# One-hot matrices of a graph-attention kernel: stored once and loaded again, or built in every edge stage

**Profiler page.** How to read it: one execution, slowest core, us unless ns; L and a number is a source line. 1 busy time by engine, 2 the same in 40 slices (tenths; PEclk the granted TensorE clock), 3 DMA queues, 4 the chain that set the end, 5 groups by cost and what they waited for, 6 DMA issues and landing times. The chain is left out here.

```text
span 3902.0 us, 61959 instructions
## 1 busy us (share of the span) xinstructions
PE 2627.4 (67%) x12204; PEld 2060.1 (53%) x12205; DVE 2283.3 (59%) x5735; ACT 1378.0 (35%) x3277; POOL 1719.9 (44%) x1649
## 2 busy tenths in 40 slices
PE   1367777665577677763799075777777773389994
PEld 0255555544355565553699043454444452389994
DVE  3457767666466676756422746788877857621112
ACT  0144444431244444421133015665565511123331
POOL 0077777740377777710254007655556500022221
PEclk9966777777776777785799587988888886589997
DMA  2155555520355555503366328666666500345555
GB/s 45 53 152 138 140 143 141 142 76 7 108 137 141 139 140 140 134 24 141 107 212 198 83 77 235 193 185 198 188 190 197 165 6 4 130 159 177 187 177 156
DMA packets 211055, 523.34 MB, mean 134 GB/s; under 512 B 67207, under 2 KB 104816, under 8 KB 202709
## 3 DMA queue, kind: packets, MB, share of 16 engines
q0 software_dynamic: 92928, 274.39, 26.6%
q1 hardware_dynamic: 117697, 246.85, 20.0%
q10 hardware_dynamic: 368, 1.46, 0.1%
HBM read 481.69 MB, written 40.86 MB: 134 GB/s over the span
## 5 line engine op out<-in xcount | busy, mean ns | idle before, releaser
L585 POOL DMA_INDIRECT e_rowbuf<-row_tab,e_idx x1380 | 1476.2, 1070 | 1075.5 <-DMA e_gates<-gate_tab 497.4
L123 PE MATMUL e_p_z<-e_rowbuf,e_hot 125*126 125x264 f32 (+2 forms) x2760 | 975.9, 500 | 32.6 <-DVE e_rowbuf L825 12.9
L123 PEld LDWEIGHTS e_p_z<-e_rowbuf,e_hot 125*126 125x126 f32 x2760 | 603.5, 239 | 273.6 <-ACT e_zb L647 145.0
L647 ACT ACTIVATE e_zb<-e_p_z 126x264 f32<-126x264 f32 (+2 forms) x1380 | 501.7, 389 | 551.1 <-PE e_p_z L123 519.2
L760 DVE TENSOR_TENSOR acc<-acc,e_zb 126x264 f32 (+1 forms) x920 | 389.3, 423 | 88.1 <-ACT e_zb L647 70.4
L825 DVE TENSOR_TENSOR e_rowbuf<-e_rowbuf 125x1280 f32<-125x1280 f32 x276 | 398.8, 1486 | 8.9 <-ACT e_rowbuf L618 8.9
L123 PE MATMUL e_p_q<-z,e_codet 125*125 x920 | 285.5, 472 | 108.1 <-issue 90.5
L1329 ACT ACTIVATE x_ht<-x_p_h,x_pack 128x128 f32<-128x128 f32 x704 | 201.2, 368 | 437.5 <-PE x_p_h L123 437.5
L123 PEld LDWEIGHTS x_p_h<-x_xt,x_pack 128*128 128x128 f32 x2816 | 337.4, 194 | 6.0
L710 PE MATMUL e_p_turn<-ident,e_sc 125*40 125x125 f32 (+2 forms) x138 | 46.7, 338 | 433.9 <-DVE e_sc L802 317.0
L123 PE MATMUL x_p_h<-x_xt,x_pack 128*128 128x128 f32 x2816 | 337.8, 277 | 0.0
(11 more groups left out here) (268 smaller groups left out, 2863.2 us busy)
## 6 DMA issues: line engine op xcount, KB each, us to landing
e_codet<-code_tab SPq DMA_DIRECT2D x138, 610.4 KB
x_pack<-in_pack SPq DMA_DIRECT2D x56, 1030.0 KB, 5.2
x_pack<-in_pack SPq DMA_DIRECT2D x64, 516.0 KB, 3.6
e_rowbuf<-row_tab,e_idx POOLq DMA_INDIRECT x1380, 4.8
x_got<-y_tab SPq DMA_DIRECT2D x20, 560.0 KB
x_w<-in_w SPq DMA_DIRECT2D x16, 512.0 KB, 9.6
x_w<-in_w SPq DMA_DIRECT2D x8, 1024.0 KB, 12.7
row_tab<-kv SPq DMA_DIRECT2D x26, 250.0 KB
```

What stands on the lines that cost most here:

```text
L123: return nc.tensor.matmul(*args, **kw)
L585: g.indirect_dma_start(out=rowbuf[k][:, q, 0:ATT[l]["ROW"]], out_offset=None, in_=row_tab[l], in_offset=bass.IndirectOffsetOnAxis(ap=idx[k ...
L647: a.activation(zb[k % KZ][:, q, :], p_z[q % NZ][:, 0:RW], ACT.Copy).then_inc(s_zb, 1)
```

**Starting point.**

- median of three runs: 3916.18 us (3904.4 to 3922.64)
- the profiled execution: 3903.82 us, span 3902.0 us
- busy share of the span: PE, DVE, ACT, POOL: 67%, 59%, 35%, 44%
- DMA: 523.34 MB, mean 134 GB/s
- L585 POOL, gathers: x1380, mean 1070 ns
- L751 DVE, `hot` in stages 0 and 1: x920, mean 298 ns by the page (268.5 us busy)
- L760 DVE, adding into `acc`, stages 0 and 1: x920, mean 423 ns
- L825 DVE, weighting the rows: x276, mean 1486 ns
- L600 ACT, first of two passes for `codet`: x138, mean 1333 ns
- L567 DMA, codes broadcast into `codet`: x138, 610.4 KB each

**Task.**

```python
def gat_layer(h, W, a_src, a_dst, src, dst, concat):     # edge stages 0 and 1
    hp = (h @ W.T).reshape(n, nh, nf)
    e = (hp[src] * a_src).sum(-1) + (hp[dst] * a_dst).sum(-1)
    e = jnp.where(e > 0, e, NEG_SLOPE * e)
    e_max = jax.ops.segment_max(e, dst, num_segments=n)
    ex = jnp.exp(e - e_max[dst])
    e_sum = jax.ops.segment_sum(ex, dst, num_segments=n)
    alpha = ex / (e_sum[dst] + 1e-16)
    out = jax.ops.segment_sum(hp[src] * alpha[..., None], dst, num_segments=n)
...
def _L1_gnn_ref(h, src, dst, W_qkv, b_qkv, W_out, b_out):  # edge stage 2
...
    score = jnp.einsum('ehd,ehd->eh', q[dst], k[src]) * SCALE
    mx = jax.ops.segment_max(score, dst, num_segments=n)
    ex = jnp.exp(score - mx[dst])
    denom = jax.ops.segment_sum(ex, dst, num_segments=n)
    attn = ex / denom[dst]
    msg = attn[:, :, None] * v[src]
    h_new = jax.ops.segment_sum(msg, dst, num_segments=n)
```

**Change tried.** Stage 0 builds both matrices as before and stores `hot` to a table in memory (630,000 bytes a batch). Stage 1 loads `hot`, still builds `codet`, and stores that (625,000 bytes a batch). Stage 2 loads both. All the new transfers are issued by SP, each in two parts of 112 and 13 rows; a batch is stored two batches after its loads were issued. Stages 1 and 2 have no comparisons for `hot`, stage 2 has no ScalarE pass for either. In stage 0 the comparison that writes a set of `hot` again waits for its store, in stage 1 the load of new codes for the store of `codet`. In stages 1 and 2 SP waits in addition for the last sum of the batch three before (`s_z`).

```diff
         v, a, g = nc.vector, nc.scalar, nc.gpsimd
+        hot_tab = nc.dram_tensor("hot_tab", (NB, W, G * (W + 1)), F32).ap()
+        codet_tab = nc.dram_tensor("codet_tab", (NB, W, G * W), F32).ap()
         gate_tab = nc.dram_tensor("gate_tab", (NP, W + 1), F32).ap()
         code_tab = nc.dram_tensor("code_tab", (NP, W), F32).ap()
         srcs_tab = nc.dram_tensor("srcs_tab", (NB, 128, G), I32).ap()
...
                         product(j, j % KP)
+        def split_rows(sp, out_of, in_of, signal):
+            for lo, hi in ((0, 112), (112, W)):
+                sp.dma_start(out_of(lo, hi), in_of(lo, hi)).then_inc(signal, 16)
         def edges(l, acc, scale):
             H, RW, dots = ATT[l]["H"], D + 2 * ATT[l]["H"], l == 2
...
                 s_rows = [gather_sem(f"{name}rows{k}") for k in range(K)]
                 s_far = sem(name + "far")
                 s_codet = sem(name + "codet")
-                s_miss = sem(name + "miss")
                 s_hot = sem(name + "hot")
+                s_hot_ld = [sem(f"{name}hot_ld{k}") for k in range(K)] if l > 0 else None
+                s_hot_st = [sem(f"{name}hot_st{k}") for k in range(K)] if l == 0 else None
+                s_codet_ld = [sem(f"{name}codet_ld{k}") for k in range(K)] if l == 2 else None
+                s_codet_st = [sem(f"{name}codet_st{k}") for k in range(K)] if l == 1 else None
                 s_q = sem(name + "q")
                 s_mul = sem(name + "mul")
                 s_red = sem(name + "red")
...
                 @block.sync
                 def _(sp):
-                    def load(n, k, r):
-                        sp.wait_ge(s_q, n * NG + NG)
-                        sp.dma_start(codet[k][:],
-                                     code_tab[bass.ds(n * G, G), :].rearrange("(o g) e -> o (g e)", o=1)
-                                     .to_broadcast([W, G * W])).then_inc(s_codes[k], 16)
+                    def tables(n, k):
                         sp.wait_ge(s_mx, n + 1)
                         sp.dma_start(idx[k][:], srcs_tab[bass.ds(n, 1)].rearrange("a p g -> (a p) g")
...
                                      gate_tab[bass.ds(n * G, G), :].unsqueeze(1)
                                      .to_broadcast([G, H, W + 1])).then_inc(s_ld[k], 16)
-                    over(sp, 0, NB, K, load)
+                    def codes(n, k):
+                        sp.dma_start(codet[k][:],
+                                     code_tab[bass.ds(n * G, G), :].rearrange("(o g) e -> o (g e)", o=1)
+                                     .to_broadcast([W, G * W])).then_inc(s_codes[k], 16)
+                    def load(n, k, r):
+                        if l == 1:
+                            tables(n, k)
+                            sp.wait_ge(s_codet_st[k], r * 32 + 32)
+                            codes(n, k)
+                        else:
+                            sp.wait_ge(s_q, n * NG + NG)
+                            if l == 0:
+                                codes(n, k)
+                            else:
+                                split_rows(sp, lambda lo, hi: codet[k][lo:hi, :],
+                                           lambda lo, hi: codet_tab[bass.ds(n, 1), lo:hi].rearrange("a p c -> (a p) c"),
+                                           s_codet_ld[k])
+                            tables(n, k)
+                        if l > 0:
+                            sp.wait_ge(s_z, n * G + G)
+                            split_rows(sp, lambda lo, hi: hot[k][lo:hi].rearrange("p g c -> p (g c)"),
+                                       lambda lo, hi: hot_tab[bass.ds(n, 1), lo:hi].rearrange("a p c -> (a p) c"),
+                                       s_hot_ld[k])
+                    def keep(n, k):
+                        if l == 0:
+                            sp.wait_ge(s_hot, n * G + G)
+                            split_rows(sp, lambda lo, hi: hot_tab[bass.ds(n, 1), lo:hi].rearrange("a p c -> (a p) c"),
+                                       lambda lo, hi: hot[k][lo:hi].rearrange("p g c -> p (g c)"), s_hot_st[k])
+                        if l == 1:
+                            sp.wait_ge(s_codet, n + 1)
+                            split_rows(sp, lambda lo, hi: codet_tab[bass.ds(n, 1), lo:hi].rearrange("a p c -> (a p) c"),
+                                       lambda lo, hi: codet[k][lo:hi], s_codet_st[k])
+                    def load_and_keep(n, k, r):
+                        load(n, k, r)
+                        keep(n - 2, (k - 2) % K)
+                    if l == 1:
+                        for k in range(K):
+                            sp.sem_inc(s_codet_st[k], 32)
+                    load(0, 0, 0)
+                    load(1, 1, 0)
+                    over(sp, 2, NB, K, load_and_keep)
+                    for n in (NB - 2, NB - 1):
+                        keep(n, n % K)
+                    for k in range(K):
+                        if l == 0:
+                            sp.wait_ge(s_hot_st[k], 32 * len(range(k, NB, K)))
+                        if l == 1:
+                            sp.wait_ge(s_codet_st[k], 32 + 32 * len(range(k, NB, K)))
                 @block.gpsimd
                 def _(pool):
...
                         a.activation(codet[k][:], codet[k][:], ACT.Relu, scale=-1.0, bias=ones[0:W, 0:1]
                                      ).then_inc(s_codet, 1)
-                    def distance(n, k, q):
-                        a.activation(hot[k][:, q, :], iota_row[0:W, 0:W + 1], ACT.Abs, scale=-1.0,
-                                     bias=mcode[:, bass.ds(n * G + q, 1)]).then_inc(s_miss, 1)
-                    def one_hots(n, k):
-                        act.wait_ge(s_miss, n * G + G)
-                        a.activation(hot[k][:], hot[k][:], ACT.Relu, scale=-1.0, bias=ones[0:W, 0:1]
-                                     ).then_inc(s_hot, G)
                     def weigh(n, k):
                         act.wait_ge(s_df, n + 1)
                         a.activation(rowbuf[k][0:W, :, V0 + D:V0 + D + H],
...
                                       zb[k % KZ][HEAD:HEAD + 1, pairs * part:pairs * (part + 1), :]
                                       ).then_inc(s_hs[part if dots else k], 16)
-                    def batch(n, k, r, codes=True, hots=dots, ahead=True):
+                    def batch(n, k, r, codes=True, ahead=True):
                         if codes and not dots:
...
                             a.activation(zb[k % KZ][:, q, :], p_z[q % NZ][:, 0:RW], ACT.Copy).then_inc(s_zb, 1)
                             if dots and q == part:
                                 heads(n, k, 0)
-                            if hots:
-                                distance(n + K, k, q)
                         if dots:
                             if ahead:
                                 weigh(n + 1, (k + 1) % K)
-                            if codes:
-                                code_t(n + 3, *slot(k, r, 3, K))
-                            if hots:
-                                one_hots(n + K, k)
                         heads(n, k, HS - 1)
-                    code_t(0, 0, 0)
-                    code_t(1, 1, 0)
-                    if dots:
-                        for k in range(K):
-                            for q in range(G):
-                                distance(k, k, q)
-                            one_hots(k, k)
+                    if not dots:
+                        code_t(0, 0, 0)
+                        code_t(1, 1, 0)
                     weigh(0, 0)
-                    if dots:
-                        code_t(2, *slot(0, 0, 2, K))
-                    coded = NB - (3 if dots else 2)
-                    over(act, 0, coded, K, batch)
-                    for n in range(coded, NB):
-                        batch(n, n % K, n // K, codes=False, hots=dots and n + K < NB, ahead=n + 1 < NB)
+                    over(act, 0, NB - 2, K, batch)
+                    for n in range(NB - 2, NB):
+                        batch(n, n % K, n // K, codes=False, ahead=n + 1 < NB)
                     for k in range(KZ * HS):
                         act.wait_ge(s_hs[k], 16 * (1 + len(range(k % KZ, NB, KZ))))
...
                     pe.sem_inc(s_z, K * G)
                     pe.sem_inc(s_q, K * NG)
-                    def spread(n, k, turn=None):
+                    def spread(n, k, r, turn=None):
                         wins = windows_of(mybir.EngineType.PE, n)
-                        pe.wait_ge(s_codet, n + 1)
+                        if dots:
+                            pe.wait_ge(s_codet_ld[k], r * 32 + 32)
+                        else:
+                            pe.wait_ge(s_codet, n + 1)
                         if dots:
                             for q in range(NG):
                                 if q == 1 and turn is not None:
...
                     def batch(n, k, r, ahead=True):
                         if ahead:
```

(31 more changed lines are left out.)

**Forecast.** The prediction took GpSimd's gathers to bound stages 0 and 1 and VectorE stage 2. From 3916 us it took 9 us off for stage 2 and added 8 us for starts and late loads: about 3915 us, range 3855 to 3985.

**After the run.** Run time went up by 0.79%.

The changed kernel takes 3942.56 us (median of five, 3935.33 to 3967.23), the kernel before 3916.18 us. The ratio is 1.0079 with a 95% interval of 1.004 to 1.0118: slower, by 0.8%.

What follows compares the result with a forecast made beforehand.

Steps and rivals of the forecast that it cites:

- What bounds the stages: Edge stages 0 to 2: GpSimd's gathers bound stages 0 and 1, VectorE bounds stage 2, idle some 101 of 600 us.
- Stage 0 loses nothing: Edge stage 0: the new store costs no time, having over a batch before VectorE needs the buffer.
- Neither is the bounding engine there: VectorE in stage 1, ScalarE in stage 2: the work removed, 2.9 us a batch of comparisons in stage 1, is not on the bound.
- the faster side: Over 0.5% faster, chance 0.27: needs shorter gathers with fewer VectorE instructions beside them, or stage 2 regaining its 34.4 us.
- Less 9 us in stage 2: Stage 2: 9 us less, because VectorE waited for ScalarE's weights only 6.5 us in 600.
- Plus 8 us for starts and late loads: Added 8 us for starts and the odd late load; three buffers absorb rows landing some microseconds later.
- the chain from last sum to store to codes: Stage 1, SP's order: codes may reach ScalarE late; 1.5 us in each of 46 batches would give about 3985 us.
- chance for slower: Whole kernel: the chance that the change makes it slower, 0.33, against 0.4 for the same and 0.27 for faster.
- Traffic: Stage 1: 1.255 MB more a batch, 90 GB/s over 14.0 us, raising the DMA share from 0.54 to 0.89.

**Why the prediction was wrong.**

**The main cause.** The prediction was 3915 us, no change. The changed kernel became 0.8% slower because of the order of transfers in edge stage 1. There the issuing engine SP waits for the last sum of an old batch, then loads the one-hot matrix, then stores the transpose, and may load new codes only when that store has landed. Codes came late to ScalarE (206.6 us of waiting in 520 us; next to nothing before), which meanwhile copied no sums, and in the end GpSimd waited for sums before it could gather: it was without a gather for 220.3 us of the stage instead of 167.7 us. With nothing but the store moved ahead of the wait and the load, at the same bytes, the stage fell from 704.4 to 657.1 us and the kernel from 1.0079 to 0.9977 of the time before.

**What bounds the stages: right.** The prediction took GpSimd's gathers as the bound of stages 0 and 1 and VectorE as that of stage 2. Stage 2 lost 284 us of ScalarE's work and did not get shorter (818.7 and 825.2 us); VectorE's busy time there was 639.3 and 639.5 us.

**Stage 0 loses nothing, since its store has over a batch of time: right.** It took 739.4 and 741.1 us with the new store in it.

**"Neither is the bounding engine there": wrong for the comparisons.** The prediction gave no gain for ten VectorE comparisons a batch, since GpSimd bounds stage 1. But they made GpSimd's own gathers longer. In six kernels without them in stage 1, the changed one among them with 484.1 us, the 460 gathers took 483.3 to 486.1 us; in the two with them (the kernel before, and the changed one with the comparisons back), 504.0 and 502.9 us. This gain of about 20 us was there, and the prediction had it only as a condition for the faster side.

**Less 9 us in stage 2: wrong.** The prediction took VectorE's wait for ScalarE's weights as gone with ScalarE's other passes. It stayed, 8.5 us over the whole stage before and after. The stage took 6.5 us more in the changed kernel, and 2.6 to 12.2 us more in six variants of it, each with one or two of its transfers or waits moved or taken away. In the changed kernel VectorE waited 5.5 us longer for the turned maxima and 1.9 us longer for its first rows. In the two kernels that load the one-hot matrix a batch later, so that SP does not stand at a sum, the excess was 2.6 and 3.3 us; the rest is not settled.

**Plus 8 us for starts and late loads: the term that failed.** The prediction reckoned that rows would land a few microseconds later and that three sets of buffers would absorb it. It named the chain from last sum to store to codes, called it the strongest way to slower, priced it at 1.5 us a batch (69 us in all), and then left it out of the sum, with 8 us for starts and late loads as the only price. Measured, the time without a gather grew by 52.6 us, 1.14 us a batch; less the 20 us of shorter gathers that makes the 32.7 us of the profile. So the chain was named rightly and even priced somewhat high; what failed is that the sum took it as absorbed by the buffers. The prediction's chance for slower, 0.33, was not small, but its forecast was no change. A term that can be priced from rows to about the length of a batch (store, then codes, at a high DMA share) belonged in the sum, not beside it.

**Codes behind the tables.** The prediction did not speak of another part of the changed order: in stage 1 the codes also moved behind the index and gate tables, which wait for the maxima of an old batch. Before, ScalarE's pass over the codes began 26.8 us after their issue, in the changed kernel 9.4 us after it, each time after a wait (batches 9 to 40). No run puts the codes ahead of the tables with all the transfers in place; with the store of the transpose moved ahead and the codes left behind the tables the stage was already 14.6 us shorter than before, so this place by itself is not what made the kernel slower.

**Traffic.** 90 GB/s were to be added to 139, and the share of the DMA engines was to be 0.89. Measured were 210 GB/s and 0.74 over the longer stage 1 (134 and 0.52 before), 225 GB/s and 0.82 with the store earlier. The bytes were carried; what they cost, as far as these runs show, is landing time, and that hurt where something waited for the landing.

**What to carry to other kernels.**

When a buffer is stored and then loaded anew, draw the ring of the engine that issues the transfers: every wait in its order, and the landing time under the new load, must add up to less than the period of the loop: 13.9 us a batch here, where a store and the wait for its landing alone took 10.7 us in the mean. Issue a store as soon as its data exist, ahead of anything that waits for a later stage of the pipeline; here that order alone was worth 1.0% of the kernel. Before calling work on an idle engine free or worthless, look whether it lengthens the instructions of the engine that bounds.

**What the runs showed of the hardware.**

- GpSimd's gathers are longer beside VectorE's work. In stage 1 of the kernel before, 1180 to 1660 us, the 90 gathers that met neither a comparison nor a weighting of rows took 0.945 us in the mean and 0.95 at most; the 163 that met a comparison (125x126, one input in SBUF, 0.30 us) but no weighting took 1.053 us, up to 1.43; 34 that met a weighting (125x1280, two inputs in SBUF, 1.49 us) and no comparison took 1.82 us, up to 2.22. These figures do not part the comparison from its neighbour: all 163 also met an addition into the accumulator (126x258, two inputs in SBUF, 0.42 us). In the changed kernel, without comparisons, 118 gathers that met an addition and no weighting took 1.03 us in the mean, up to 1.24; yet 15 of the kernel before that met an addition alone took 0.945 us. What the comparisons cost in all is shown by the runs with and without them: 502.9 and 504.0 us for 460 gathers against 483.3 to 486.1. The Trainium skill, SBUF — State Buffer, section "Who interferes with whom", says that `tensor_scalar` can enter a mode in which VectorE takes the ports that it shares with GpSimd, and that whichever of the two issues second then waits. The comparisons are such instructions, and the 20 us in 460 gathers agree with it in kind; which mode ran is in no trace here.
- A store of 547 KB and one of 63.5 KB, with loads of 551 KB and 610 KB around them and gathers beside them, let the waiting engine issue the next codes 10.7 us later in the mean (6.3 to 15.3 in 32 cases) in the changed kernel, and 13.1 us later (11.4 to 15.0 in 33) with the load of the one-hot matrix a batch later, in stages that moved 210 and 213 GB/s. The Trainium skill, DMA: Bandwidth & Descriptors, section "Two DMAs through the same engine are not ordered", advises to wait for the first transfer's semaphore before the dependent one is issued. The load of new codes overwrites what the store reads, so the link from store to codes stays by this advice; no run here took it away from a store that read that buffer. It is the store's place in SP's order that is free, and moving it was worth 47.3 us of stage 1.
- ScalarE waited 161 us in 490 us for codes in two kernels whose stage 1 took 657.1 and 662.1 us, with GpSimd 173.2 and 176.0 us without a gather; 192 us in the same 490 us went with 704.4 and 220.3 us. The sum of a wait does not say what it costs; the gaps of the bounding engine do.
